# Layer 0's inverse transform in row groups, its squares summed on TensorE, the next image's modes loaded earlier

## The edit

The stage i0 gets a function of its own, `inverse_modes0`; i2 keeps the old one.

- `zx` is held twice, in partitions 0 to 63 and 64 to 127, by two loads of 64 rows, 2 MB each. The transform works on four channels at a time (n of 16), matmuls with 64 rows of contraction in alternating row groups, each row group with a PSUM tile of its own. Of these tiles of 4 x 256 columns, DVE copies the even n and ACT the odd ones. The clearing at line 645 and the matmuls of line 544 are gone.
- The squares of a piece are summed by 8 matmuls of 512 columns with a matrix of 1/32 of 32 columns, four column groups side by side, into one PSUM tile `sums` over the whole image. They stand on TensorE behind the next piece's 8 matmuls. DVE's reduction at line 604 is gone. It sums `acc` and `sums` once an image (`totals`), after its third copy of the next image's transform.
- SP loads the modes of image b + 1 behind x of piece 2 of image b.
- DVE adds the bias row to both copies of `zx` right after its last add of the image.

```diff
+def inverse_modes0(nc, B, zd, ky_mat, kx_mat, res, out_l, out_g, stats, bias, bias_scale):
...
+    NQ = C // 4
+    NFQ = NP * 2 * NB
+    HELD = 3 * NB
...
+        fp = m.ps("fp", [P, 4, 512])
+        sums = m.ps("sums", [P, 512])
+        tp = m.ps("tp", [P, 2 * C])
...
+                for h in range(2):
+                    sp.dma_start(km[h * kr:(h + 1) * kr, :], ky_mat).then_inc(s_const, 16)
+                    sp.dma_start(brow[h * kr:h * kr + 1, :], bias.rearrange("(a c) -> a c", a=1)).then_inc(s_const, 16)
+                sp.dma_start(kxm[:, :], kx_mat).then_inc(s_const, 16)
+                def modes(b):
+                    for h in range(2):
+                        sp.dma_start(zx[h * kr:(h + 1) * kr, :, :, :].rearrange("p k q o -> p (k q o)"),
+                                     zd[bass.ds(b, 1)].rearrange("a p k q o -> (a p) (k q o)")).then_inc(s_z, 16)
+                def body(b, more):
+                    for wc in range(NP):
+                        if more and wc == 3:
+                            sp.wait_ge(s_vp, b * NQ + NQ + 1)
+                            modes(b + 1)
+                        sp.wait_ge(s_fused, b * NFQ + wc * 2 * NB + HELD - 2 * NB)
+                        sp.dma_start(xr[:, wc % 2, :, :],
+                                     res[bass.ds(b, 1), :, wc * WC:(wc + 1) * WC, :]
+                                     .rearrange("a (r p) w c -> p (a r) (w c)", p=P)).then_inc(s_x[wc % 2], 16)
+                modes(0)
+                if B > 1:
+                    with sp.Fori(0, B - 1) as b:
+                        body(b, True)
+                body(B - 1, False)
...
+                def squares(b, wc):
+                    pe.wait_ge(s_sq, b * NP + wc + 1)
+                    for r in range(2):
+                        for g in range(4):
+                            n = (g // 2) * NB + 2 * r + g % 2
+                            last = nc.tensor.matmul(sums[g * 32:(g + 1) * 32, :], share[:, :], sq[:, n * 512:(n + 1) * 512],
+                                                    start=(wc == 0 and r == 0), stop=(wc == NP - 1 and r == 1))
+                    last.then_inc(s_sum, 1)
+                def body(b, first):
+                    pe.wait_ge(s_zb, b * 2 + 2)
+                    if not first:
+                        pe.wait_ge(s_fused, b * NFQ + HELD)
+                        pe.sem_inc(s_pe, 1)
+                    zv = zx[:, :, :, :].rearrange("p k q o -> p (k q) o")
+                    for n in range(NQ):
+                        j = n % 2
+                        pe.wait_ge(s_vused[j], b * (NQ // 2) + n // 2 + 1)
+                        pe.sem_inc(s_pe, 1)
+                        for k in range(2):
+                            for h in range(2):
+                                rows = slice(h * kr, (h + 1) * kr)
+                                last = nc.tensor.matmul(fp[:, 2 * j + h, k * W:(k + 1) * W], zv[rows, :, 4 * n + 2 * k + h],
+                                                        km[rows, :], start=True, stop=True)
+                        last.then_inc(s_vp, 1)
+                        if n == 2 and not first:
+                            squares(b - 1, NP - 1)
+                    if not first:
+                        group_sums(b - 1)
+                    for j in range(2):
+                        pe.wait_ge(s_vused[j], b * (NQ // 2) + NQ // 2 + 1)
+                    for wc in range(NP):
+                        for r in range(2):
+                            for i in range(NB):
+                                n = (wc * 2 + r) * NB + i
+                                pe.wait_ge(s_fused, b * NFQ + n + HELD - 3)
+                                pe.sem_inc(s_pe, 1)
+                                w0 = wc * WC + i * WIN
+                                nc.tensor.matmul(fp[:, n % 4, :], kxm[:, r * P:(r + 1) * P],
+                                                 v[:, w0:w0 + WIN, :].rearrange("p w c -> p (w c)"),
+                                                 start=True, stop=True).then_inc(s_f, 1)
+                        if wc:
+                            squares(b, wc - 1)
...
+                def finish(b):
+                    squares(b, NP - 1)
+                    group_sums(b)
+                for_images(pe, body, finish)
+            def evict(n):
+                src = fp[:, 2 * (n % 2):2 * (n % 2) + 2, :].rearrange("p h (k w) -> p w k h", k=2)
+                return v[:, :, 4 * n:4 * n + 4].rearrange("p w (k h) -> p w k h", h=2), src
...
+                def totals(b):
+                    dve.wait_ge(s_acc, b * NP + NP + 2)
+                    for h in range(2):
+                        cs = slice(h * HALF, (h + 1) * HALF)
+                        last = nc.vector.reduce_sum(tot[:, 0, cs], acc[:, h * CH:(h + 1) * CH].rearrange("p (n c) -> p c n", c=HALF),
+                                                    axis=AX.X)
+                    last.then_inc(s_accfree, 1)
+                    dve.wait_ge(s_sum, b * NP + NP + 1)
+                    for h in range(2):
+                        rows, cs = slice(h * 64, (h + 1) * 64), slice(h * HALF, (h + 1) * HALF)
+                        last = nc.vector.reduce_sum(tot[rows, 1, cs], sums[rows, :].rearrange("p (n c) -> p c n", c=HALF), axis=AX.X)
+                    last.then_inc(s_tot, 1)
+                def body(b, first):
+                    dve.wait_ge(s_z, b * 32 + 32)
+                    for h in range(2):
+                        row = zx[h * kr:h * kr + 1, 0, 0, :]
+                        nc.vector.tensor_tensor(row, row, brow[h * kr:h * kr + 1, :], ALU.add).then_inc(s_zb, 1)
+                    for n in range(0, NQ, 2):
+                        dve.wait_ge(s_vp, b * NQ + n + 2)
+                        nc.vector.tensor_copy(*evict(n)).then_inc(s_vused[0], 1)
+                        if n == 4 and not first:
+                            totals(b - 1)
+                    if not first:
+                        finish(b - 1)
...
+                    for wc in range(NP):
+                        j = wc % 2
+                        dve.wait_ge(s_x[j], b * (8 * NP) + 16 * (wc // 2) + 16)
+                        dve.wait_ge(s_store[j], (b * (NP // 2) + wc // 2 + 1) * 64)
+                        dve.wait_ge(s_acc, b * NP + wc + 1)
+                        if wc >= 2:
+                            dve.wait_ge(s_sq, b * NP + wc - 1)
+                        elif not first:
+                            dve.wait_ge(s_sq, b * NP + wc - 1)
+                        for r in range(2):
+                            for i in range(NB):
+                                n = (wc * 2 + r) * NB + i
...
+                def body(b, first):
+                    for n in range(1, NQ, 2):
+                        act.wait_ge(s_vp, b * NQ + n + 2)
+                        dst, src = evict(n)
+                        nc.scalar.activation(dst, src, ACT.Copy).then_inc(s_vused[1], 1)
+                    if not first:
+                        finish(b - 1)
+                    for wc in range(NP):
+                        j = wc % 2
+                        act.wait_ge(s_fused, b * NFQ + (wc + 1) * 2 * NB + HELD)
+                        for s, out in enumerate((out_l, out_g)):
+                            for r in range(2):
+                                act.dma_start(out[bass.ds(b, 1), r * P:(r + 1) * P, :, wc * NW:(wc + 1) * NW, :]
+                                              .rearrange("a p u n c -> (a p) u (n c)"),
+                                              xo[:, j, s * CH:(s + 1) * CH].rearrange("p (r u n c) -> p r u (n c)", r=2, u=WIN, c=HALF)[:, r])\
+                                    .then_inc(s_store[j], 16)
+                        act.wait_ge(s_sum, b * NP + wc + 1)
+                        nc.scalar.activation(sq[:, :], xo[:, j, :], ACT.Square).then_inc(s_sq, 1)
...
-    inverse_modes(nc, "i0", B, zd0, ins["ky0"], ins["kx0"], x, None, x1l, x1g, stats1,
+    inverse_modes0(nc, B, zd0, ins["ky0"], ins["kx0"], x, x1l, x1g, stats1,
                   ins["L0_conv_b"], float(PIX * np.sqrt(W * NF)))
```

123 lines of the change are left out of this document (added).

## The computation

```python
x = x + _L0_conv_ref(_gn(x), fw1, fw2, W, b)   # spectral convolution, 32 x 32 modes
x = x + _L1_conv_ref(_gn(x), ...)              # window attention and a global mixer in frequency
x = x + _L2_conv_ref(_gn(x), ...)              # 16 x 16 modes
x = x + _L3_conv_ref(_gn(x), ...)              # coherent semantic attention

def _L0_conv_ref(x, fw1, fw2, W, b):
    ...
    out = jnp.fft.irfft2(out_ft, s=(N, M))
    ...
    res = out @ W + b
    return jax.nn.relu(res + out)
```

## The kernel as it stood

| | |
|---|---|
| median of 3 runs | 17322.93 us (17317.54 to 17329.57) |
| profiled execution | 17317.6 us, its span 17314.9 us |
| the stage i0 | 1290.7 to 2900 us of the span |
| busy in the span | PE 65%, DVE 61%, ACT 45%, POOL 32% |
| the stage from 1300 to 2880 us | PE 872, DVE 882, ACT 488, POOL 525 of 1580 us; granted clock 0.79 |

### Profiler output for the unedited kernel

How to read it: one execution, slowest core, us unless ns; L and a number is a source line. 1 busy time by engine, 2 the same in 40 slices (tenths; PEclk the granted TensorE clock), 3 DMA queues, 4 the chain that set the end, 5 groups by cost and what they waited for, 6 DMA issues and landing times. The chain is left out here.

```text
span 17314.9 us, 298406 instructions
## 1 busy us (share of the span) xinstructions
PE 11319.6 (65%) x106498; PEld 8501.8 (49%) x106498; DVE 10538.2 (61%) x20160; ACT 7801.7 (45%) x13586; POOL 5542.3 (32%) x3307
## 2 busy tenths in 40 slices
PE   8795555999999997999999898666649600000002
PEld 3593333777777776888888887233324200000001
DVE  3115556777777775666666232267726699777773
ACT  5212323777777774555555223523445311444441
POOL 0003333555555551111111453034423399100001
PEclk9657877999999999999999999989879855555555
DMA  6665554111111111110000999765554455100007
GB/s 262 162 128 180 165 184 141 39 42 39 41 40 39 42 39 44 44 59 40 40 40 40 320 363 339 266 218 220 221 215 101 113 197 200 38 11 11 11 11 273
DMA packets 1260011, 2153.75 MB, mean 124 GB/s; under 512 B 95122, under 2 KB 938018, under 8 KB 1168418
## 3 DMA queue, kind: packets, MB, share of 16 engines
q1 hardware_dynamic: 872834, 1631.54, 28.7%
q10 hardware_dynamic: 365344, 446.77, 7.9%
q0 software_dynamic: 20608, 58.22, 1.1%
HBM read 1346.21 MB, written 790.14 MB: 123 GB/s over the span
## 5 line engine op out<-in xcount | busy, mean ns | idle before, releaser
L1008 POOL TENSOR_TENSOR la_s<-la_s,la_mx 128x512 f32<-128x512 f32 x2048 | 2093.1, 1043 | 1563.9 <-DVE la_mx L967 1563.6
L2162 PE MATMUL fp_tp<-fp_idn,fp_f 128*128 128x128 f32 x512 | 89.5, 350 | 3514.6 <-DMA fp_f<-ft 3497.1
L2162 PEld LDWEIGHTS fp_tp<-fp_idn,fp_f 128*128 128x128 f32 x512 | 81.2, 186 | 3523.4 <-issue 3307.1
L559 PE MATMUL i_fp<-i_v,i_kxm 128*128 128x512 f32 x2048 | 1084.3, 691 | 675.6 <-DVE i_xo L621 412.7
L1047 ACT ACTIVATE la_et<-la_pt 128x512 f32<-128x512 f32 x2048 | 1120.2, 598 | 821.3 <-PE la_pt L879 821.3
L879 PE MATMUL la_pt<-la_idn,la_s 128*128 128x128 f32 x8192 | 1171.0, 288 | 285.5 <-issue 185.1
L2034 ACT ACTIVATE cs_junk<-cs_num 8x256 f32<-8x256 f32 x1024 | 425.9, 416 | 1863.2 <-DVE cs_num L2097 1629.7
L967 DVE TENSOR_REDUCE la_mx<-la_s 128x16 f32<-128x1024 f32 x1024 | 1243.1, 1214 | 17.7
L657 POOL TENSOR_TENSOR i_acc<-i_acc,i_xo 128x4096 f32<-128x4096 f32 x112 | 993.7, 8872 | 718.5 <-DVE i_xo L621 457.6
L959 DVE TENSOR_TENSOR la_s<-la_ps,la_post 128x2048 f32<-128x2048 f32 x512 | 1168.0, 2281 | 29.6 <-PE la_ps L865 29.3
L695 ACT ACTIVATE i_sq<-i_xo 128x4096 f32<-128x4096 f32 x128 | 463.0, 3617 | 1478.6 <-DVE i_part L604 691.3
(11 more groups left out here) (245 smaller groups left out, 28454.2 us busy)
## 6 DMA issues: line engine op xcount, KB each, us to landing
f_xt<-in_x SPq DMA_DIRECT2D x128, 1024.0 KB, 8.0
i_xr<-in_x SPq DMA_DIRECT2D x64, 2048.0 KB, 8.2
x<-pj_o SPq DMA_DIRECT2D x64, 2048.0 KB, 10.1
f_xt<-x SPq DMA_DIRECT2D x128, 1024.0 KB, 13.9
i_xr<-x SPq DMA_DIRECT2D x64, 2048.0 KB, 12.0
x<-i_xo ACTq DMA_DIRECT2D x64, 2048.0 KB, 12.7
cs_xt<-x SPq DMA_DIRECT2D x96, 1024.0 KB, 6.8
out<-cs_xt SPq DMA_DIRECT2D x96, 1024.0 KB, 4.8
```

The lines of the kernel that those rows point to most:

```text
L559: nc.tensor.matmul(fp[n % 4][:, :], kxm[:, r * P:(r + 1) * P], v[:, w0:w0 + WIN, :].rearrange("p w c -> p (w c)"), start=True, stop=True). ...
L1008: nc.gpsimd.tensor_tensor(sv, sv, mb, ALU.subtract).then_inc(s_sub, 1)
```

## A guess before measuring

It took ACT with its queue as the pieces' new bound, and engines waiting for each other in the gap. Seven periods -217, first image -19, last -13, tail -7: -256 us, so 17062 us; range 16935 to 17165 us.

## Measured

| | before | after |
|---|---|---|
| median | 17324.5 us (4 runs) | 16932.7 us (4 runs, 16927.4 to 16940.7) |
| span of the profiled execution | 17314.9 us | 16930.4 us |
| first transposition of attention, that is, i0 done | 2929.4 us | 2641.5 us |
| from there to attention's last transposition | 3563.2 us | 3475.0 us |
| period of an image in i0, mean of 7 | 199.5 us | 164.3 us |

Of the 384.5 us between the two spans, 287.9 were saved up to the end of i0, 88.2 in the attention stage, whose code the change does not touch, and 8 in all behind it.

What follows compares the result with a forecast made beforehand.

Steps and rivals of the forecast that it cites:

- What it saves there is saved in the whole: Step on stage i0: with barriers on both sides, its whole saving of 256 us shows in the kernel's time.
- The pieces: Term for a middle image of i0, up to piece 7 complete: 114 us in place of 115.4, gaining 1.4 us.
- S(0): End of ACT's Square of the piece numbered in brackets, from piece 0 complete: 35 us for piece 0, 16.6 before.
- The chain: In a middle image of i0, successive ends of ACT's Square, 13.2 us a piece, put piece 7 at 112 us.
- second estimate: For piece 7 in i0: 91 us without modes, with 12.5 for each of two loads, 116 us.
- The pair of loads: The two loads of modes into 64 partitions, per image of i0: 10.5 us each, 21 us together.
- The gap: Term for i0, piece 7 to the next image's first add: 47.2 us in place of 76.9, gaining 29.7 us.
- The ends: Terms outside i0's seven periods: first image -19 us, last image -13, the tail behind its piece 7 -7.
- Rival 1: Stores do not crawl beside the modes in i0, transfers bound the pieces: -354 us, 16964 us; chance 0.18.
- Rival 2: The pair of modes' loads in i0 also delays piece 1's stores by 15 us: -151 us, 17167 us; chance 0.10.
- Rival 3: TensorE bounds i0's pieces, squares at 6.9 us or 13.7 at half clock: slower, 17971 us; chance 0.05.
- Rival 4: The earlier load frees nothing in i0's gap, which shrinks only to 56.5 us: -182 us, 17136 us; chance 0.10.

Runs made afterwards that it cites:

- e1: Kernel before, with 360 idle semaphore increments in TensorE's program of i0, ahead of its last matmul: 17244.9 us, attention 3465.8 us.
- e7: Kernel before, with only the head of TensorE's attention loop placed at a multiple of 256 instructions: 17335.4 us in one run, attention 3581.1 us.
- e8: Kernel before, with a branch hint each round for the jump back of TensorE's attention loop: 17188.1 us, attention 3439.3 us.
- e2: The change, but with both loads of the next modes behind x of piece 7, where they stood before: 16931.3 us.
- e3: Kernel before, with only the modes' load moved behind x of piece 2, as one load of 64 rows: 17311.4 us.
- e5: The change, but each row group gets only its own channels, by one 2.1 MB load into 128 partitions instead of two into 64: 16810.9 us.
- e6: Kernel before, with only the squares summed on TensorE, the last piece's at the end of the image: 17179.4 us.
- e4: The change, but with the squares summed on DVE as before, not on TensorE: 17042.9 us.
- e9: Kernel of e5, but its one load of modes is made by two loads of 64 partitions, same bytes to the same places: 16853.2 us.
- e11: Kernel of e5, with the hint on the jump back of attention's loop on TensorE, DVE, ACT and POOL: 16573.2 us, attention 3240.1 us.
- e12: The change with three edits: modes by halves in one load, acc summed by TensorE, hints on attention's loop: 16514.4 us.

## Review

### Why the prediction was wrong, point by point

- **"What it saves there is saved in the whole"** is the step that failed. The prediction took the barriers as the end of the change's effect, and gave what stands behind them no term and no bound. But the new code lies ahead of attention's code. Attention's loop had 285.5 us of idle time at its jump back before; 61.3 of it went, and with it 27 us of TensorE's busy time, 88.2 us in all. e1 shows that code ahead of the stage alone does as much (97 us), e7 and e8 that the wait depends on where the loop lies and on its jump. Which property of the place makes it good or bad stays open. Without the 88 us the run would have been 17021 us, well inside the range. In i0 itself 32 us more were gained than forecast, spread over the terms below; with the 8 behind attention, that would have stayed inside the range.
- **The pieces** gained 4.8 us an image (115.4 to 110.6), not 1.4. S(0) was 37.3 (35 forecast), piece 2 at 49.4 (46), a steady piece 13.0 (13.2), S(5) 100.6 (101) and piece 7 ten behind it. The chain gave 112 and nearly held; the 114 came from raising it towards a second estimate, at 12.5 for each load. The pair of loads was sized well: piece 7 comes at 110.6 with it and at 89.4 in the last image, without it, so 21.2 us (21 forecast). That ACT with its queue is the new bound is doubtful: DMA at 97% in that stretch suggests that its stores took as long as the transfers let them. The number of a piece was right, the name probably not.
- **The gap** was 53.2 us from piece 7 to the next piece 0, 54 forecast, and each row in it is near: S(7) 15.6 behind piece 7 (15.5), a pair of quads 2.66 (2.75), the wait for the totals 7.03 (6.5), the squares 2.84 (3.8), between 1.92 at full clock and 3.64 at half (below).
- **The ends**: first image -18.0 (-19), last image -15.0 (-13), tail about -8 (-7). With the periods, 7 x 35.24 = 246.7 in place of 217, that is 288.
- **Rival 1** (no crawl of stores) fell: 32.26 us of held queue. Its time was near the measured one by accident. **Rival 2** fell: S(1) was 44.6. **Rival 3** fell: the squares' 16 records took 1.92 us, or 3.64 where TensorE had stood idle for 5 us before them, every second time in the quiet pieces; neither is near 6.9 or 13.7. **Rival 4** fell: from piece 7 to the next add it was 46.7 us, not 56.5.
- **The early load**, named in the change as a part of its own, is worth nothing either way (e2, e3), while two loads of 64 partitions cost 13.7 us an image more than one of half the bytes into 128 (e5).

By parts, in i0: the squares on TensorE bring 165 us alone (e6), or 136 as the last step (e4); all the rest of the change together, the transform in row groups with its double load above all, brings 152 without them (e4). The transform and the totals' new place were not tested apart.

### What to carry to other kernels

A barrier ends a stage, not its influence. Ahead of a prediction, look through the loops behind the edit for a wait of the same few microseconds in each round at the row behind the jump back, and put it into the range with both signs (attention gained 88 us here, layer 3's stage lost 94 in e6). Such a wait is worth removing first; a hint on the jump in one loop, on all its engines, gave more here than half of the whole change. And where several chains of a piece are nearly equal, look at the transfers' share of busy time in that stretch before naming the bound.

### What was not expected of the hardware

- The same attention code took 3563, 3466, 3507, 3478 and 3581 us, by what stood ahead of it (before, e1, e6, e9, e7); no rule for good places was found, only that they differ by up to 116 us (e5 to e7).
- The pause at the jump costs TensorE its clock as well: at half for 310.6 us of attention before, 218.4 after, and for none in e11, whose pauses are 1.4 us long.
- A releaser's name in a wait can hide a jump: 197 us named "POOL la_s" in e8, and 224 in the kernel after, fell to 19, with 58 named issue, when the other engines had the hint too (e11).
- The matmuls in four column groups over `acc`, 2.49 us for 16 records in e12, followed the squares without a gap, and took DVE's 7.07 us of reduction off the path.
